# Lower experts' tiles gathered straight into SBUF, their results copied into the higher experts' order

## The edit

Lower lists are no longer built in DRAM. VectorE works out, for every row of the 33 lower tiles, which sorted row belongs there, and GpSimd gathers each tile with an indirect DMA into its buffer, over a plain load that supplies blank rows. A lower tile's result isn't scattered to the output: VectorE writes it beside the rows (buffers are now 262 values wide), and SyncE stores rows and results together in a second DRAM tensor. From there 28 copies, now contiguous and in 16 pieces each, put them in the order of the higher experts. A higher tile adds the lower result to its own before the one scatter-add of both, which leaves 70. The order of items becomes 6 whole, 17 lower duals, 14 whole, 17 higher duals, 17 whole.

```diff
-    HEAD = 14
-    TAIL = 1
...
+    HEAD, MID = 6, 14
+    lowers, highers = [(1, d) for d in range(DUALS)], [(2, d) for d in range(DUALS)]
+    wholes = [(0, p) for p in range(FULL)]
+    order = wholes[:HEAD] + lowers + wholes[HEAD:HEAD + MID] + highers + wholes[HEAD + MID:]
...
-        tile_in = sb("tile_in", [P, NR, ROW])
+        tile_in = sb("tile_in", [P, NR, WIDE])
...
+            def store_part(n):
+                s = partial.index(n)
+                e.wait_ge(s_t_out, n + 1)
+                if s >= NS:
+                    wait_done(e, partial[s - NS])
+                e.dma_start(listed_rows[s * P:(s + 1) * P, :], tile_in[:, n % NR]).then_inc(s_part_out[s % NS], 16)
...
+            def copy_part(r, l):
+                if (r, l) not in part_at:
+                    some = [m for m in (range(l, LISTS) if l >= LISTS // 2 else range(l, LISTS // 2)) if m >= r]
+                    for k, at in ((0, part_from), (1, part_at)):
+                        at.update(zip([(r, m) for m in some], row_numbers(part_row[0:1, k, r, l:l + len(some)], LISTED - P)))
+                e.wait_ge(s_listed[l], listed(l, r))
+                e.dma_start(listed_at(part_at[r, l], 16), listed_at(part_from[r, l], 16)).then_inc(s_listed[l], 16)
...
-            for n in range(TILES):
-                if n not in rows_at:
-                    load_rows(n)
+            for n in range(HEAD):
                 load_tile(n)
...
+            for n in partial:
+                store_part(n)
+                while loaded <= n - BEHIND + NR and order[slot_with[loaded]][0] != 2:
+                    load_tile(loaded)
+                    loaded += 1
+            for n in partial[-NS:]:
+                wait_done(e, n)
+            for r, l in parts:
+                copy_part(r, l)
...
+            for l in sorted(range(LISTS), key=lambda l: parts.index((l, l))):
+                pad_list(l)
...
+            for n in range(loaded, TILES):
+                load_tile(n)
...
+            def gather(j):
+                n = partial[j]
...
+                e.wait_ge(s_t_in[n % NI], 16 * (n // NI + 1))
+                e.wait_ge(s_gather_row, 1 if j < EARLY else 2)
+                if j >= NG:
+                    e.wait_ge(s_gathered[j % NG], 16 * (j // NG))
+                e.indirect_dma_start(
+                    tile_in[:, n % NR, 0:ROW], None, sorted_rows[0:STEP, :],
+                    bass.IndirectOffsetOnAxis(ap=gather_row[:, j:j + 1], axis=0), bounds_check=STEP - 1, oob_is_err=False).then_inc(s_gathered[j % NG], 16)
...
             e.drain()
-            for n in range(TILES):
+            for j in range(ENTRIES):
+                gather(j)
+                if EARLY <= j < EARLY + HEAD:
+                    add_to_out(j - EARLY)
+            e.drain()
+            for n in range(HEAD + ENTRIES, TILES):
                 add_to_out(n)
-                if n in DRAINED:
-                    e.drain()
...
+            def gather_rows(some, before):
+                n = some.stop - some.start
+                e.tensor_tensor(reached[:, some], entry_part[:, some].rearrange("p (n a) -> p n a", a=1).broadcast_to([P, n, EDGES]),
+                                edge[:, :].rearrange("p (a e) -> p a e", a=1).broadcast_to([P, n, EDGES]),
+                                ALU.is_ge).then_inc(s_jump, 1)
...
+                        if kind == 1:
+                            e.tensor_scalar(tile_in[:, n % NR, ROW:ROW + D], y_h, weight, None, ALU.mult).then_inc(s_t_out, 1)
+                        else:
+                            free_out(n)
+                            e.scalar_tensor_tensor(out=t_out[:, out_of[n] % NO], in0=y_h, scalar=weight, in1=tile_in[:, n % NR, ROW:ROW + D],
+                                                   op0=ALU.mult, op1=ALU.add).then_inc(s_t_out, 1)
...
-            sum_up(15)
-            list_ranges()
-            list_tables_of_entries()
+            table_ranges()
+            list_tables_of_entries()
+            jumps()
+            sum_up(15)
+            gather_rows(slice(0, EARLY), 0)
+            entry_tables()
+            source_rows()
+            gather_rows(slice(EARLY, ENTRIES), 3)
```

More of the change, by code:

```diff
@@ L43, in build @@
     STEP = STRIDE * P
+    WIDE = 2 * ROW
     LISTS = E - 1
     SPAN = -(-(LISTS * (P - 1) + P) // P)
-    NONE = P + Q + 2 + STEP
     NONES = LISTS * (P - 1) // P
     PADS = LISTS + NONES
[L49 to L55, removed]
+    LAST = STRIDE * (N - P) + Q - 1
+    assert Q <= STRIDE
     SLOTS = N // P
@@ L59, in build @@
     DUALS = (ENTRIES + 1) // 2
+    HIGHER = (ENTRIES + 1) * P
+    NONE = HIGHER + LISTS * SPAN * P
+    LISTED = NONE + NONES * P
     TABLED = 2 * DUALS
+    EDGES = Q + LISTS + NONES
     WN = 2 * M
@@ L67, in build @@
     assert T == 64 and D == P and M == 2 * P and E == 8
-    HEAD = 14
-    TAIL = 1
[L71 to L81, removed]
+    HEAD, MID = 6, 14
+    assert PADS < MID and HEAD + MID < FULL
+    lowers, highers = [(1, d) for d in range(DUALS)], [(2, d) for d in range(DUALS)]
+    wholes = [(0, p) for p in range(FULL)]
+    order = wholes[:HEAD] + lowers + wholes[HEAD:HEAD + MID] + highers + wholes[HEAD + MID:]
     WORK = len(order)
@@ L109, in build @@
         list_no = sb("list_no", [P, LISTS, E])
-        base_row = sb("base_row", [P, 2, LISTS, E])
+        base_row = sb("base_row", [P, LISTS, E])
         same_list = sb("same_list", [P, 2, LISTS, E])
-        list_step = sb("list_step", [P, 2, LISTS])
-        padding = sb("padding", [P, PADS, ROW])
+        blank = sb("blank", [P, FILL, ROW])
         beta_all = sb("beta_all", [P, E])
@@ L192, in build @@
         list_sum = sb("list_sum", [P, 4])
+        none_start = sb("none_start", [P, NONES])
+        edge = sb("edge", [P, EDGES])
+        jump_to = sb("jump_to", [P, EDGES])
+        jump_by = sb("jump_by", [P, 1 + EDGES])
+        jump = sb("jump", [P, EDGES])
+        entry_part = sb("entry_part", [P, ENTRIES])
+        begun = sb("begun", [1, LISTS, E])
+        pad_base = sb("pad_base", [1, LISTS])
+        moved = sb("moved", [P, ENTRIES])
+        gather_row = sb("gather_row", [P, ENTRIES], I32)
         list_table = sb("list_table", [P, 4])
         part_row = sb("part_row", [1, 2, LISTS, LISTS], I32)
-        pad_row = sb("pad_row", [1, 2, LISTS], I32)
+        pad_row = sb("pad_row", [1, LISTS], I32)
         entry_e = sb("entry_e", [1, 2, TABLED], I32)
@@ L241, in parts_of, with listed, wait_done, wait_in @@
             return LISTS - l if k == 0 else l + 1
[L243 to L251, removed]
-        def added(n):
-            return 16 * (n // NR + 1)
+        def listed(l, r):
+            return 16 * r
+        longest = sorted(range(LISTS), reverse=True)
+        ways = LISTS // 2 + 1
+        turns = [[(r, l) for r in range(l + 1)] for l in longest]
+        for later, first in zip(turns[ways:], reversed(turns[:ways])):
+            first.extend(later)
+        parts = [turns[w][r] for r in range(LISTS) for w in range(ways)]
+        assert sorted(parts) == [(r, l) for r in range(LISTS) for l in range(r, LISTS)]
+        def added(n):
+            return 16 * (out_of[n] // NA + 1)
+        def wait_done(e, n):
+            if n in partial:
+                s = partial.index(n)
+                e.wait_ge(s_part_out[s % NS], 16 * (s // NS + 1))
+            else:
+                e.wait_ge(s_t_added[out_of[n] % NA], added(n))
+        def wait_in(e, n):
+            if n in partial:
+                s = partial.index(n)
+                e.wait_ge(s_gathered[s % NG], 16 * (s // NG + 1))
+            else:
+                e.wait_ge(s_t_in[n % NI], 16 * (n // NI + 1))
+        NA, NI, NG, NS = 14, 6, 4, 4
+        partial = [n for n in range(TILES) if order[slot_with[n]][0] == 1]
+        out_of = {n: o for o, n in enumerate(n for n in range(TILES) if n not in partial)}
+        numbered = range(HEAD + ENTRIES + 1, HEAD + ENTRIES + 1 + PADS)
+        assert numbered[0] % NR == 0 and numbered[-1] < HEAD + ENTRIES + MID and len(partial) == ENTRIES
+        EARLY = 9
         s_const, s_pairs, s_warm = sem("const"), sem("pairs"), sem("warm")
@@ L294, in build @@
         s_listed = [sem(f"listed{l}") for l in range(LISTS)]
-        s_t_in = [sem(f"t_in{i}") for i in range(NR)]
+        s_t_in = [sem(f"t_in{i}") for i in range(NI)]
         s_t_transposed, s_tile_T = sem("t_transposed"), sem("tile_T")
@@ L299, in build @@
         s_t_down, s_t_part, s_t_out = sem("t_down"), sem("t_part"), sem("t_out")
-        s_t_added = [sem(f"t_added{i}") for i in range(NR)]
-        CONSTS = 17
+        s_t_added = [sem(f"t_added{i}") for i in range(NA)]
+        s_gathered = [sem(f"gathered{i}") for i in range(NG)]
+        s_jump, s_gather_row = sem("jump"), sem("gather_row")
+        s_part_out = [sem(f"part_out{i}") for i in range(NS)]
+        CONSTS = 18
         PAIR_STEPS = 14
-        DRAINED = (HEAD - 1, 58)
+        BEHIND = 4
         def scatters(g):
@@ L348, in load_tile @@
```

(159 more changed lines are left out.)

97 lines of the change are left out of this document (43 added, 54 removed).

## The computation

```
x = x + causal_attention(layernorm(x), ctx, ctx)      # per sequence, scale 128**-0.5
t = layernorm(x)
logits = t @ gate_w.T                                 # 8 experts
idx  = top_k(logits + beta, 2);  c = sigmoid(logits[idx])
expert(e, t) = (silu(t @ gate_proj[e]) * (t @ up_proj[e])) @ down_proj[e]     # 128 -> 256 -> 128
out = x + sum over the two chosen e of c_e * expert(e, t) + shared_expert(t)
```

## Baseline

| what | us |
|---|---|
| time, median of 3 runs (lowest to highest) | 428.29 (426.97 to 431.65) |
| the profiled execution: its time, its span | 428.23, 426.5 |
| TensorE busy | 368.7 |
| GpSimd busy | 288.8 |
| first and last expert matmul of the items starts at | 185.8, 399.5 |
| first, last copy of a list starts (56 of them) | 190.7, 277.8 |
| TensorE busy from 400 to 410, from 410 to the end | 1.81, 0 |
| GpSimd busy from 400 to 410, from 410 to the end | 8.17, 9.06 |

### Profiler output for the unedited kernel

How to read it: one execution, slowest core, us unless ns; L and a number is a source line. 1 busy time by engine, 2 the same in 40 slices (tenths; PEclk the granted TensorE clock), 3 DMA queues, 4 the chain that set the end, 5 groups by cost and what they waited for, 6 DMA issues and landing times.

```text
span 426.5 us, 10721 instructions
## 1 busy us (share of the span) xinstructions
PE 368.7 (86%) x3162; PEld 305.0 (72%) x3165; DVE 258.8 (61%) x1114; ACT 242.2 (57%) x575; POOL 288.8 (68%) x319
## 2 busy tenths in 40 slices
PE   7887999999979988899970999999999999999600
PEld 3443766665555554589970999999999999999600
DVE  5777999897788487766540455555555555555400
ACT  3696989787778564246550366556556556555200
POOL 7758788786658748305540358888888488888883
PEclk9999999999999989999996799999999999999955
DMA  6964346774331112156663557777555355554432
GB/s 207 366 193 157 120 131 211 243 231 125 93 113 64 63 46 69 58 139 91 97 84 90 89 95 117 113 112 118 74 70 77 45 71 72 71 74 50 39 32 23
DMA packets 56296, 46.23 MB, mean 108 GB/s; under 512 B 6824, under 2 KB 45488, under 8 KB 56240
## 3 DMA queue, kind: packets, MB, share of 16 engines
q1 hardware_dynamic: 39360, 34.49, 29.4%
q0 software_dynamic: 16880, 11.05, 20.9%
HBM read 26.79 MB, written 22.48 MB: 116 GB/s over the span
## 4 chain that ended last, share of the span: by engine, by line
PE 56%; issue 8%; POOL 8%; SPq 7%; DVE 7%; another core or an unknown queue 3%; ACT 3%; DMA 2%; POOLq 1%; DVEq 0%; ACTq 0%
PE gu_pair L1673 24%; PE bank L1692 12%; POOL out L569 4%; PE bank L1613 4%; SPq L386 4%; PE bank L1592 3%; PE bank L1601 3%; PE bank L1650 2%; POOL rstd L488 2%; SPq L372 2%; PE gu_pair L1538 1%; PE gu_pair L1550 1%; ACT rows L749 1%; DMA sorted_rows<-sorted_rows 1%
## 5 line engine op out<-in xcount | busy, mean ns | idle before, releaser
L569 POOL DMA_INDIRECT out<-t_out,tile_in x103 | 160.0, 1553 | 83.0 <-DVE t_out L1280 47.9
L1673 PE MATMUL gu_pair<-tile_T,W_slot 128*128 128x128 f32 x1120 | 138.4, 277 | 0.5 <-ACT tile_T L817 0.5
L1673 PEld LDWEIGHTS gu_pair<-tile_T,W_slot 128*128 128x128 f32 x1120 | 132.4, 194 | 0.7 <-issue 0.7
L1259 DVE SCALAR_TENSOR_TENSOR t_hid<-t_silu,gu_pair 128x512 f32<-128x512 f32 (+1 forms) x71 | 48.3, 681 | 80.5 <-ACT t_silu L838 39.5
L838 ACT ACTIVATE t_silu<-gu_pair 128x512 f32<-128x512 f32 (+1 forms) x71 | 41.9, 590 | 92.4 <-PE gu_pair L1673 80.3
L828 ACT ACTIVATE W_slot<-W 128x512 f32 x140 | 80.0, 621 | 9.1 <-issue 5.8
L527 POOL DMA_INDIRECT sorted_rows<-rows,slot x64 | 64.7, 1011 | 23.8 <-issue 20.5
L1692 PE MATMUL bank<-W_down,t_hid 128*128 x560 | 75.1, 277 | 0.0
L1692 PEld LDWEIGHTS bank<-W_down,t_hid 128*128 128x128 f32 x560 | 69.1, 194 | 0.2 <-issue 0.2
L1650 PE MATMUL bank<-ident,tile_in 128*128 128x128 f32 x103 | 23.2, 279 | 13.0 <-issue 13.0
L1601 PE MATMUL bank<-xn_T,shared_gu 128*128 128x512 f32 x64 | 32.9, 607 | 1.4 <-ACT silu_g L813 1.4
(11 more groups left out here) (153 smaller groups left out, 466.0 us busy)
## 6 DMA issues: line engine op xcount, KB each, us to landing
tile_in<-sorted_rows SPq DMA_DIRECT2D x103, 65.5 KB, 2.0
x_sb<-x SPq DMA_DIRECT2D x16, 256.0 KB, 4.5
c_T<-ctx_cols SPq DMA_DIRECT2D x16, 256.0 KB
c_sb<-ctx SPq DMA_DIRECT2D x16, 256.0 KB
out<-acc SPq DMA_DIRECT2D x16, 256.0 KB
sorted_rows<-sorted_rows SPq DMA_DIRECT2D x56, 65.5 KB
sorted_rows<-padding SPq DMA_DIRECT2D x1, 2096.0 KB, 14.2
out<-t_out,tile_in POOLq DMA_INDIRECT x103
```

The costliest lines, as they stand in the source:

```text
L569: e.indirect_dma_start(out_flat, bass.IndirectOffsetOnAxis(ap=tile_in[:, n % NR, ID:ID + 1].bitcast(I32), axis=0), t_out[:, n % NO], None, ...
L1259: e.scalar_tensor_tensor(out=t_hid[:, i % 2, 0:n * M], in0=t_silu[:, 0:n * M], scalar=0.5, in1=gate_up_pair[i % 2][1][:, 0:n * M], op0=ALU ...
L1673: r = e.matmul(bank[:, c:c + P], W_slot[:, i % TX, h, at:at + P], tile_T[:, i % TX, tile], start=True, stop=True, skip_group_check=True)
```

## Timing with the edit

Slower: a run takes 7.6% more time than it did.

The changed kernel takes 461.47 us (median of 10 runs, 458.51 to 462.58), against 428.3 us before: the ratio is 1.0758, with a 95% interval of 1.0726 to 1.0791. The profiled execution has a span of 457.7 us, against 426.5 us.

What follows compares the result with a forecast made beforehand. Bounds: TensorE's wait for the lower lists' fill, then GpSimd's scatter-add tail. Removing both takes 32 us from 428; VectorE work, gathers and copies return about 10, giving 406 us, range 398 to 418.

Steps and rivals of the forecast that it cites:

- The 16 us of stall at the lower lists go: TensorE's first lower tile: 13 us idle and about 3 us of half clock vanish, unless the gathers are late.
- The fill takes some 30 us against 39 us of whole items: Higher lists: 28 copies, seven deep in four chains, 2.5 to 3 us a step, behind 14 whole items; 0 to 5 us lost.
- 0 to 5 us lost to gathers: Lower tiles: 33 gathers at about 1.3 us with issue, the last landing near 247 us, when TensorE asks for it.
- About 16 of the 18 us of tail go: Kernel's end: only 70 scatter-adds remain, and GpSimd works off its backlog during 17 whole items placed last.
- About 5 us of added VectorE work ahead of the first items: Before the first item's hidden step: address arithmetic on VectorE adds about 5 us.
- The forecast way to no gain: Gathers cost as much as scatter-adds, the last landing 17 us late; copy steps of 4 us add 5 us: 428 us.

## Looking back

### Why the prediction was wrong

The prediction was 406 us and the kernel took 461.5 us. The main cause is that SyncE's fill of the higher experts' lists became one serial block, from 278 to 345 us, behind only 14 whole items, and left TensorE idle for 38.6 us, where the kernel before was idle for 13.0 us at its own fill. With the copies reordered, so that one register load serves several, and 14 more whole items in front of the higher duals, this stall was zero and the kernel took 430.1 us. The second cause is the gathers, which cost some 18 us.

- **"The 16 us of stall at the lower lists go": right, and given back later.** That stall is gone. The kernel before had built its second set of lists one copy at a time between tile loads, under 167 us of TensorE work without a gap; the higher lists now need results of the lower stage, so all of their fill comes at one place.
- **"The fill takes some 30 us against 39 us of whole items": the step that failed.** The prediction priced the 28 copies by their latency: four chains side by side, seven copies deep, at 2.5 to 3 us a step. From issue to landing a copy took 2.4 us, so the latency was sized well, but it didn't set the pace. SyncE issues the four copies of a step one after the other, and that took 7.3 us: 51.3 us for the seven steps, of which 27.0 us were 56 loads of addresses into registers and 14.7 us the issue of the copies at 0.52 us each. Paddings, blank tiles and the first tile's load brought the fill to 66.7 us. Nor did 39 us of items lie over it, but 28.0 us: the fill began at 278.2 us, 7.0 us into them, and TensorE, which asks for a tile two items ahead, stopped at 306.2. With nothing changed but the order of the four copies, one pair of loads served up to four of them, the loads fell by 13.4 us and the time by 13.1 us, to 448.4 us; had the landing of copies set the pace, it would not have moved. The kernel before had shown the queue's price, with ten such loads among its first 28 copies in place of 56 (start, us, what; L386 issues its copies):

```profile
190.67 27.71 SPq L386 DMA_DIRECT2D sorted_rows<-sorted_rows  x28
```

- **"0 to 5 us lost to gathers": wrong by 13 us or more.** GpSimd's own cost was forecast well, 1009 ns a gather and 1.3 us with issue. But the stretch of 6 whole items and 17 lower duals took 83.7 us with the gathers and 65.7 us without them, and leaving them out took 19.6 us off the time (441.9 us). A part of it, 9.5 us, came before any gathered tile was due: during a run of ten gathers issued one behind the other, VectorE stood for 11.1 us and TensorE for 4.9 us at items that use no gathered tile. With two in flight instead of four that stop was gone, yet the duals then waited for their tiles, and the time was 460.6 us (one run).
- **"About 16 of the 18 us of tail go": nearly right.** From TensorE's end to the kernel's the time fell from 24.7 to 10.6 us, so 14.1 us went. The last scatter-add starts 3.4 us after TensorE's end instead of about 17.
- **"About 5 us of added VectorE work ahead of the first items": too high.** The first item starts 1.7 us later. Without gathers, the 23 items take 65.7 us, no more than 23 times the 2.85 us of an item, so little more than that can be hidden in it.
- **The forecast way to no gain** named gathers and a slower copy step, with 428 us. Both were the right places, and both were priced too low, the copy step above all: 4 us was the worst allowed for what took 7.3 us.

With neither loss, gathers left out and the fill hidden, the kernel took 416.8 us, ratio 0.9736, about 11 us less than the kernel before. That kernel leaves out work that the change needs, so the 11 us, in place of the 22 us forecast, are what the idea could give at most in this form; the stall and the gathers cost more than it.

What stays open is how gathers hold up engines that don't wait for them, and how much of the 18 us is that and how much is tiles that came late. It isn't the rows that they fetch: by the packets in the trace, the gathers of the long stop fetched none. Which other part it is (descriptors, index reads, semaphores) wasn't tried.

### What to carry to other kernels

Price a run of dependent transfers by the issuing queue first: add up the register loads and issues that the queue makes one after the other, and compare that with the latency of the chain. When addresses come from memory, the order in which transfers are issued decides how many loads there are; an order that meets the group's first member last loads the same values again and again. And a fill that must wait for results needs as much independent work between its start and its first user as the whole of it takes, so count the items put there against the queue's time, not against the transfer's.

### What the runs showed that was not expected

- A copy from DRAM to DRAM in 16 pieces of 8 KB costs SyncE as much issue time (median 521 ns) as one in 128 rows of 524 bytes did (524 ns).
- A run of gathers at 1.3 us each slowed TensorE, ScalarE, VectorE and SyncE together, though by the trace its gathers fetched no rows (16 packets of 32 bytes each): single register moves on SyncE took up to 712 ns instead of 29, while VectorE stood still for 11.1 us. Scatter-adds, one per 1.86 us, show nothing of the kind: from 280 to 320 us of the kernel before GpSimd was busy with them for 33.3 of 40 us, and TensorE had no gap.
- TensorE's granted clock was 0.50 (1.2 GHz) at the end of the stall of 13 us and of the one of 39 us alike, and full again (2.4 GHz) within the next ten microseconds or so of work. The first item behind the long stall took 3.9 us instead of 2.85, the one behind the short stall 4.8 us, so the clock's price didn't grow with the stall.
